# Moving VectorE's two-operand work inside a pair, and one more tile of exponentials for GpSimd, in an attention kernel

**Profiler page.** How to read it: one execution, slowest core, us unless ns; L and a number is a source line. 1 busy time by engine, 2 the same in 40 slices (tenths; PEclk the granted TensorE clock), 3 DMA queues, 4 the chain that set the end, 5 groups by cost and what they waited for, 6 DMA issues and landing times.

```text
span 4231.6 us, 62442 instructions
## 1 busy us (share of the span) xinstructions
PE 4131.3 (98%) x23200; PEld 2379.5 (56%) x23200; DVE 3307.9 (78%) x3333; ACT 2709.2 (64%) x4868; POOL 3839.7 (91%) x1865
## 2 busy tenths in 40 slices
PE   8999999999999999999999999999999999999997
PEld 5555555555555555555555555555555555555552
DVE  6777887777887788877778877878777788778774
ACT  4666666666666666666666666666666666666664
POOL 3999999999999999999999999999999999999996
PEclk8999999999999999999999999999999999999997
DMA  5323334323343233343332432333432324323321
GB/s 168 81 71 71 80 86 101 84 73 87 77 101 96 71 71 82 85 100 91 81 76 74 100 96 72 70 84 83 116 89 70 77 70 101 96 75 70 82 71 45
DMA packets 173198, 356.57 MB, mean 84 GB/s; under 512 B 32992, under 2 KB 72032, under 8 KB 172896
## 3 DMA queue, kind: packets, MB, share of 16 engines
q1 hardware_dynamic: 172896, 352.58, 34.1%
HBM read 77.21 MB, written 38.27 MB: 27 GB/s over the span
## 4 chain that ended last, share of the span: by engine, by line
PE 81%; DVE 9%; POOL 3%; ACT 3%; issue 2%; DMA 0%; SPq 0%; POOLq 0%; ACTq 0%; DVEq 0%
PE ps_s L674 22%; PE ps_o L702 20%; PE ps_m L689 18%; PE ps_x L767 7%; PE ps_x L748 5%; DVE row_neg L643 5%; POOL sums L446 3%; PE ps_x L778 3%; ACT probs L523 2%; DVE y L624 2%; PE ps_x L726 1%; PE ps_x L732 1%; PE ps_x L756 1%; DVE parts L560 1%; DVE inv_sum L591 1%
## 5 line engine op out<-in xcount | busy, mean ns | idle before, releaser
L446 POOL TENSOR_TENSOR sums<-sums,probs 128x1024 f32<-128x1024 f32 x1280 | 3037.4, 2412 | 107.6 <-ACT probs L523 105.3
L523 ACT ACTIVATE probs<-ps_s 128x512 f32<-128x512 f32 x4096 | 2285.8, 598 | 1237.4 <-PE ps_s L674 1227.8
L643 DVE TENSOR_REDUCE row_neg<-ps_m 128x1 f32<-128x1024 f32 x2048 | 2439.1, 1213 | 727.5 <-PE ps_m L689 723.3
L674 PE MATMUL ps_s<-q_stack,k_stack 98*128 98x512 f32 x4096 | 1581.8, 443 | 50.4 <-ACT probs L523 42.1
L674 PEld LDWEIGHTS ps_s<-q_stack,k_stack 98*128 98x128 f32 x4096 | 732.7, 188 | 778.8 <-issue 355.7
L689 PE MATMUL ps_m<-k_stack,q_stack 96*128 96x512 f32 x4096 | 1136.2, 398 | 6.1 <-DVE row_neg L643 3.2
L702 PE MATMUL ps_o<-probs,v 128*32 128x512 f32 x8192 | 993.0, 603 | 0.0
L446 POOL TENSOR_TENSOR sums<-probs 128x512 f32<-128x512 f32 x512 | 738.1, 1472 | 244.8 <-ACT probs L523 244.7
L689 PEld LDWEIGHTS ps_m<-k_stack,q_stack 96*128 96x128 f32 x4096 | 773.4, 190 | 193.3 <-DVE row_neg L643 28.1
L702 PEld LDWEIGHTS ps_o<-probs,v 128*32 128x32 f32 x8192 | 214.6, 109 | 447.6 <-issue 406.1
L748 PE MATMUL ps_x<-attn,wo 128*128 128x512 f32 x500 | 253.5, 598 | 0.8 <-DVE attn L595 0.8
(11 more groups left out here) (102 smaller groups left out, 2074.1 us busy)
## 6 DMA issues: line engine op xcount, KB each, us to landing
q_stack<-parts SPq DMA_DIRECT2D x256, 256.0 KB, 4.1
k_stack<-parts SPq DMA_DIRECT2D x256, 256.0 KB, 4.4
scratch<-in_x SPq DMA_DIRECT2D x32, 1024.0 KB, 5.7
q_stack<-parts SPq DMA_DIRECT2D x256, 128.0 KB, 4.4
k_stack<-parts SPq DMA_DIRECT2D x256, 128.0 KB, 4.0
y<-in_x SPq DMA_DIRECT2D x32, 1024.0 KB, 5.0
scratch<-stat_q SPq DMA_DIRECT2D x256, 128.0 KB, 2.7
out_y<-y SPq DMA_DIRECT2D x32, 1024.0 KB, 6.9
```

The source lines that it names most:

```text
L446: pool.tensor_tensor(acc, first, probs[:, u % PRING, cols], ALU.add).then_inc(summed, 1)
L523: act.activation(probs[:, u % PRING, j * HALF:(j + 1) * HALF], ps_s[:, j % 2, :], ACT.Exp, scale=SCALE).then_inc(exp_done, 1)
L643: dve.tensor_reduce(row_neg[:, step % 2, c:c + 1], ps_m[:, c % 2, :], mybir.AxisListType.X, ALU.max, negate=True).then_inc(chunk_maxed, 1)
L674: pe.matmul(ps_s[:, j % 2, :], k_stack[0:ROWS, s // 2, j, t * P:(t + 1) * P], q_stack[0:ROWS, s // 2, s % 2, j, :], start=True, stop=True) ...
```

**Starting point.**

| What | Value |
|---|---|
| Median time | 4232.37 us |
| Profiled execution: its time, its span | 4233.46 us, 4231.6 us |
| Granted TensorE clock | 0.99 |
| TensorE matmuls busy | 4131.3 us (98%) |
| VectorE busy | 3307.9 us (78%) |
| ScalarE busy | 2709.2 us (64%) |
| GpSimd busy | 3839.7 us (91%) |
| Chain that ended last | PE 81%, DVE 9%, POOL 3%, ACT 3%, issue 2% |
| Making x_lo on VectorE, line 619 (64 times) | 2155 ns mean |
| Subtracting the mean from y in the pair shown below, line 624 | 1.22 us (tile 0), 1.88 us (tile 1) |
| Idle time of GpSimd before the pieces of line 446 | 107.6 us before the later tiles' pieces, 244.8 us before the first add of a step |

**Reference program.**

```
qkv  = x_a @ W_in[a].T + b_in[a]           # 1024 tokens x 768
s    = softmax(q * dh**-0.5 @ k.T)         # 8 heads, dh = 32, 1024 x 1024 each
o    = (s @ v) @ W_out[a].T + b_out[a]
y    = o + x_a
out  = (y - mean) * rsqrt(var + 1e-5) * gamma + beta      # over the 256 channels
```

**Modification.** GpSimd adds all eight tiles in step 1 of a pair (in the other steps still seven), so that TensorE's rowsum of that step multiplies only `sums`. The first add of a step is cut in two pieces where it was cut in four. x_lo of the next pair is made in slots 0 and 1 and not in slots 1 and 3, and its x_hi at the end of slot 31 of the pair before. The second centring of y moves from the end of slot 9 to its beginning, the second rescaling from the end of slot 25 to its beginning. The second squaring moves to slot 11, the variance to slot 13, the spreading of the reciprocal root to slot 19. The single v tile of slot 18 changes place with a pair of tiles of slot 22.

```diff
-ADDS = (KEYS - 2,) * STEPS
-PIECES = [4] + [2] * (KEYS - 3)
+ADDS = (KEYS - 2, KEYS - 1, KEYS - 2, KEYS - 2)
+PIECES = [2] * (KEYS - 1)
...
-    (9, END, "rowsum", 0, CUR), (10, END, "qk", 1, NEXT), (11, END, "var", 0, LAST), (12, END, "v", (1, 2), NEXT),
-    (13, MID, "maxrow", 2, CUR), (14, END, "qk", 2, NEXT), (16, END, "qk", 3, NEXT),
-    (17, END, "rowsum", 1, CUR), (18, END, "v", (3, 1), NEXT), (20, END, "v", (4, 2), NEXT),
-    (21, MID, "maxrow", 3, CUR), (22, END, "v", (6, 2), NEXT), (24, END, "qk", 4, NEXT),
+    (9, END, "rowsum", 0, CUR), (10, END, "qk", 1, NEXT), (12, END, "v", (1, 2), NEXT),
+    (13, MID, "maxrow", 2, CUR), (13, END, "var", 0, LAST), (14, END, "qk", 2, NEXT), (16, END, "qk", 3, NEXT),
+    (17, END, "rowsum", 1, CUR), (18, END, "v", (3, 2), NEXT), (20, END, "v", (5, 2), NEXT),
+    (21, MID, "maxrow", 3, CUR), (22, END, "v", (7, 1), NEXT), (24, END, "qk", 4, NEXT),
...
-X_HIGH, X_LOW = {(1, 4): (0, 1)}, {(1, 2): (0,), (3, 2): (1,)}
+X_HIGH, X_LOW = (SLOTS - 1, 4), {(0, 2): (0,), (1, 0): (1,)}
...
-CENTRE, SQUARES = {(8, 2): (0,), (9, 2): (1,)}, {(9, 4): (0, 1)}
-SPREAD = (17, 2)
-RESCALE, AFFINE = {(24, 2): (0,), (25, 2): (1,)}, {(25, 4): (0, 1)}
+CENTRE, SQUARES = {(8, 2): (0,), (9, 0): (1,)}, {(9, 4): (0,), (11, 4): (1,)}
+SPREAD = (19, 2)
+RESCALE, AFFINE = {(24, 2): (0,), (25, 0): (1,)}, {(25, 4): (0, 1)}
...
+def tails(steps):
+    return sum(n < KEYS - 1 for n in ADDS[:steps])
...
-                if NEXT in turn.has:
-                    for t in (X_FIRST if turn.edge(-1) else X_HIGH).get((u, place), ()):
-                        act.wait_ge(x_loaded, p.plus(1).at(N_X, N_X))
+                pairs = [p.plus(1)] * (turn.edge(-1) and (u, place) in X_FIRST)
+                pairs += [p.plus(2)] * ((u, place) == X_HIGH and p.off + 2 < PAIRS)
+                for nxt in pairs:
+                    for t in range(CT):
+                        act.wait_ge(x_loaded, nxt.at(N_X, N_X))
...
-                        act.wait_ge(tail_used, p.at(STEPS, bs + 1))
+                        act.wait_ge(tail_used, p.at(tails(STEPS), tails(bs + 1) if bs >= 0 else 0))
...
-                    ins.then_inc(tail_used, 1)
+                    if ADDS[i] < KEYS - 1:
+                        ins.then_inc(tail_used, 1)
...
-                                        start=False, stop=True, tile_position=(0, DH * j))
+                                        start=(ADDS[i] == KEYS - 1), stop=True, tile_position=(0, DH * j))
```

**Outcome.** Slower: a run takes 6.5% more time than it did.

The changed kernel takes 4510.59 us (median of 4 runs, 4508.73 to 4512.91) against 4233.26 us before (median of 4 runs, 4232.24 to 4237.64): a ratio of 1.065 (95% interval 1.0635 to 1.0672). It is 277 us slower where 55 us less were forecast. The profiled execution spans 4510.4 us.

What follows compares the result with a forecast made beforehand. TensorE was taken to bound the kernel nearly everywhere. Gains of 0.6 + 0.6 + 0.2 + 0.86 less 0.5 gave 1.8 us of 129.1 a pair, 55 us over 31 pairs: 4232 - 55 = 4177 us, range 4140 to 4215.

Steps and rivals of the forecast that it cites:

- the eighth tile's price: GpSimd in step 1: two more pieces of 2.36 us, a cheaper first add; 0.5 us a pair charged for waits.
- a tie: Slot 17: GpSimd's twelve pieces end near 2069.4, and TensorE wants `sums` near 2069.5.
- GpSimd slowed by VectorE as the danger: Slot 17: GpSimd 3 us late in every pair, net loss about 0.6 us a pair, 4250 us; slower by over 0.2%: chance 0.07.
- VectorE's work beside an idle GpSimd: Second centring (slot 9) and rescaling (slot 25) moved to slot beginnings, 0.6 us gained each; x_lo off GpSimd's busy time, 0.2 us.
- The slots around 9: Four slots, 16.88 us against 16.14 over slot 17, lose 0.74 us to ScalarE's wait for the second centring; 0.6 us recoverable.
- The rowsum matmuls: Rowsum of step 1 loses its four matmuls with ones, saving 0.86 us of TensorE a pair.

**Why the prediction was wrong.**

**The main cause.** The eighth tile makes GpSimd 3.8 us late at slot 24, where it used to be 0.30 us early. The first rescaling of y, which the change left at its place and which reads two operands from SBUF, then takes 9.5 us and not 1.2 us in 30 of the pairs, because it gets in only when GpSimd pauses. The operation `parts`, which empties a buffer that TensorE needs next, stands behind it in VectorE's order. TensorE waits 8.7 us behind it in each, with its clock at 0.50 for some microseconds after. With the eighth tile given back to TensorE and everything else kept, the kernel took 4221.59 us against 4510.59; with the eighth tile as the only change to the old kernel, 4491.58; with the rescaling replaced by a one-operand reduction of the same 1.2 us, 4201.26; with GpSimd made to pause at the end of step 2, so that the rescaling took 4.9 us, 4355.97. The last three are single runs.

**The sum of the loss.** The four slots around slot 25 last 27.51 us after the change and 16.78 us (2083.06 to 2099.84 in the chain) with seven tiles in every step and the rest of the change kept: 10.7 us. Of it 8.3 us are TensorE's longer wait before the rowsum matmuls (8.7 against 0.4 us), and 1.7 us the same 16 matmuls at half clock (1.93 + 1.71 us against 1.07 + 0.86); the other 0.7 us are the score and maxima matmuls behind them (1.15 + 1.20 us against 0.66 + 0.93), still partly at the lower clock. The chain with seven tiles:

```profile
2083.06 1.85 PE ps_o L710 x16
...
2092.55 1.07 PE ps_x L734 x8
2093.61 0.86 PE ps_x L741 x8
2094.47 0.66 PE ps_s L682 x2
2095.13 0.93 PE ps_m L697 x4
...
2099.84 1.85 PE ps_o L710 x16
```

A pair now lasts 138.2 us, half of 1999.65 to 2276.12 by the starts of the same output projection matmuls in the chain, where it was 129.1 us before the change: 9.1 us over 31 pairs are 282 us, and 277 were measured.

**The step that failed: the eighth tile's price.** The forecast priced it at one place, whether GpSimd ends step 1 before TensorE wants `sums` at slot 17, called that a tie, and charged 0.5 us a pair. There the tie came true and cost even less. In the changed kernel the twelve pieces end at 2060.75 us (2032.51 + 28.24) and TensorE starts on `sums` at 2060.89; it waited for `sums` 1.0 us in the whole run, although the first add took 5.42 us and not the 4.8 estimated. GpSimd's timeline there:

```profile
2026.26 5.42 POOL L452 TENSOR_TENSOR sums<-probs 128x1024 f32<-128x1024 f32 x2 [4.46 <-ACT probs L531]
2032.51 28.24 POOL L452 TENSOR_TENSOR sums<-sums,probs 128x1024 f32<-128x1024 f32 x12 [0.83 <-ACT probs L531]
```

But from 2032.51 GpSimd works without a gap until the pause at 2095.43, so a late end of step 1 is a late step 2. The forecast never carried the lag on to slot 24, where the old kernel had 0.30 us to spare and the changed one is 3.8 us late. In place of the 0.5 us charged, the four slots around slot 25 lost 10.7 us a pair. It did see GpSimd slowed by VectorE as the danger; the blocking that counted went the other way.

**The trace of before held a warning.** The rescalings of the old kernel, all 64 in one line (ns min/median/max):

```profile
L627 DVE TENSOR_TENSOR y<-y,scratch x64: 1215/1550/14722, 289.1 to 4224.7; 128x1024 f32<-128x1024 f32 x64
```

One took 14.7 us, in the last pair with its own softmax, where there is no next pair to project: TensorE's slots are shorter there, GpSimd falls behind (it ends step 2 13.6 us after the rescaling starts), and the rescaling stands for six of its pieces. The page's group shows only a mean; the warning was the maximum.

**VectorE's work beside an idle GpSimd (forecast 0.2 us for x_lo, 0.6 us each for centring and rescaling).** The mechanism was right: in the middle pairs with seven tiles both x_lo, both centrings and both rescalings take 1.2 us beside a GpSimd that pauses or is about to, where the old kernel had 2.2 us for x_lo and 1.9 us for the second centring. The size was wrong. That kernel gained 12.5 us in all (4234.08 to 4221.59), 0.4 us a pair and not 1.4. The slots around 9, which the forecast had losing 0.74 us, went from 16.88 to 16.79 us in the kernel after (2019.46 to 2036.25), 0.1 us and not 0.6: ScalarE no longer stands for the centring, but two centrings now lie ahead of a maximum and of `parts`, and TensorE waits 0.4 us for `parts` before the rowsum. Most of the loss was moved and not taken back. Around slot 25 the gain is 0.3 us and not 0.6: 17.08 us before (2092.12 to 2109.20 in the chain), 16.78 with seven tiles.

**The rowsum matmuls (forecast 0.86 us).** The mechanism was right and the size a little off. Before, the rowsum of step 1 took 0.86 us for the last tile (from 2070.24) and 0.86 us for `sums`; after, only the second group is left, and it takes 1.07 us, so 0.65 us are saved:

```profile
2060.89 1.07 PE ps_x L741 x8
```

The seven-tile kernel and the one-operand one, 4221.59 and 4201.26 us, differ by the eighth tile and the rescaling alone: 20.3 us, 0.66 us a pair. The second is a single run with a reduction for the rescaling, so this is an estimate of what the tile is worth without the contention, and not a measurement of it alone.

**The ports that the two engines share.** The Trainium skill, in SBUF — State Buffer, section "Who interferes with whom", says that a VectorE instruction with two SBUF inputs contends with a GpSimd instruction that reads SBUF, and that `tensor_reduce` never does on trn2. By that rule the trace agrees: 9.5 us for the two-operand rescaling, 1.21 us for the reduction at the same place. The same page says, in section "SBUF: two separate sides", that whichever of the two starts first has the shared pair of ports for its whole instruction, and the other blocks. Here the rescaling did not get in when the running instruction ended: it stood for that one and three more of GpSimd's, two of which became ready only after it had asked. The measurement decides; why GpSimd kept its turn stays open.

**What to carry to other kernels.**

When an engine that runs in one unbroken stream gets more work, carry its lag forward to every place where it touches another engine, and not only to the first consumer of its result. Where VectorE reads two SBUF operands beside a stream on GpSimd, look for the pause it fits into and measure the margin. Here GpSimd's step ended 0.30 us before the rescaling or 0.13 us after it at no cost, and 2.99 us after it the rescaling took 8.96 us. And read the maximum of such instructions, not the mean. Taking work from the engine with 98% busy and giving it to the one with 91% is a gain (about 0.5% here, 4221.59 to 4201.26 us, by a single run without the rescaling) only if no such place lies behind.

**What the hardware showed beyond expectation.**

A waiting VectorE instruction did not get its turn when the running GpSimd instruction ended. In the changed kernel GpSimd started its next pieces, unslowed, at 1.4, 3.7 and 6.0 us after the rescaling had started; two of those pieces became ready only 1.4 and 2.9 us after it, later than VectorE's request. In the old kernel the same kind of instruction got in when the running piece ended (x_lo 2.2 us, second centring and second rescaling 1.9 us, 120 times). What went with it in the traces is how far GpSimd was behind: by the time between the end of the exponential that the running piece adds and the start of VectorE's instruction, GpSimd was 1.5 to 2.4 us late where VectorE got in next, and 8.7 to 8.8 us (after), 9.1 us (eighth tile alone) and 3.0 us (the old kernel's last pair) where it stood until the pause. That is a correlation over a few places, with one early exception at 4.0 us in the kernel with the eighth tile alone; why GpSimd keeps its turn when it has a backlog was not tried and stays open.

TensorE's clock fell while it was empty. It was granted at 1.00 (2.4 GHz) up to 2092, at a mean of 0.81 from 2092 to 2096, within which it fell, and at 0.50 (1.2 GHz) from 2096 to 2103, though TensorE worked again from 2099.50. From 2103 to 2107 the mean is 0.78: it rose there. In the Trainium skill, TensorE: Matmul & The Clock Gate, section "What's actually happening", an idle state of 1.2 GHz and a busy one of 2.4 GHz are listed; the 0.50 and the 1.00 granted here agree with them.
